# Two-layer attention and routed-expert kernel: the two batches overlapped inside the expert loop, row scales moved off GpSimd, gates by tanh

### Which function is being tuned?

```python
x = x + linear_attention(layernorm(x))            # 16 heads, depthwise conv of width 3, projection
x = x + moe0(layernorm(x))                        # 8 experts, top 2, 128 -> 512 -> 128, exact gelu
x = x + recurrence(layernorm(x))                  # below, scan over the 1024 tokens of a batch
x = x + moe1(layernorm(x))                        # 8 experts, top 2, gelu(gate0) * gate1, 128 -> 2*256 -> 128

# recurrence
r = sigmoid(x @ Wa + ba); i = sigmoid(x @ Wx + bx)
at = sigmoid(Lam) * exp(-r * log(8.0))
bt = sqrt(1.0 - at * at) * (i * x)
y[t] = at[t] * y[t-1] + bt[t]
```

### Which lines change?

- The table of slot tiles gets 24 segments in place of 16: full tiles of batch 0, the one tile per expert in which batch 0 ends, and the rest. All of batch 0's tokens thus lie in the first 23 slot tiles. Tiles 0 to 15 have their table entries from batch 0's counts alone; rows of tiles 9 and later still wait for batch 1's scatters.
- SP reloads batch 0's expert results when tile 23 is sent. Its sums, LayerNorm and first gate products stand in DVE's, PE's and ACT's streams between slot tiles 32 and 38 of layer 0, and in layer 1 its sums stand after slot tiles 36 and 37 and its store follows. Batch 1 comes after the loop.
- PSUM banks are laid out anew: the transposed slot tile has one bank in place of two, and it is made after the up product of the tile ahead of it, no longer before; up products take turns in two banks in place of three.
- Row scales: ACT takes the root of the variance, DVE the reciprocal, and ACT normalizes the rows (`Identity` with scale and bias). Only layer 1's first LayerNorm of batch 0 keeps POOL's `pow` and DVE's normalizing.
- Gates: sigmoid is written as tanh of half the argument; the halves go into the exponentials' scales and biases, and at squared is a second exponential.
- Batch 0's routing in layer 0 comes ahead of batch 1's attention products on PE and DVE.

```diff
-SEGMENTS = 2 * EXPERTS
+PART = BT * TOP
+FIRST = (BT * P * TOP + EXPERTS * (P - 1)) // P
+SEGMENTS = 3 * EXPERTS
...
-LOTS = [(0, EARLY)] + [(j, min(j + 10, SLOT_TILES)) for j in range(EARLY, SLOT_TILES, 10)]
 HELD = 10
-CONSTS = 28
+LOTS = [(0, EARLY), (EARLY, PART)] + [(j, min(j + HELD, SLOT_TILES)) for j in range(PART, SLOT_TILES, HELD)]
...
+        t3_bank = [bank[5], bank[6], bank[0], bank[1]]
+        r_bank = [bank[7], bank[6], bank[2], bank[4]]
+        i_bank = [bank[5], bank[7], bank[3], bank[0]]
+        yT_bank = [bank[5], bank[6], bank[5], bank[6]]
...
                 elif i == 1:
                     pads()
-                    sp.wait_ge(s[f"rows1_{l}"], 1)
                     sp.wait_ge(s[f"scat1_{l}"], 16 * BT * TOP)
                     sp.wait_ge(s[f"pads_{l}"], 16 * EXPERTS)
+                elif i == 2:
...
+        def sp_collect(sp, l, b):
+
+            last = l * SLOT_TILES + (FIRST if b == 0 else SLOT_TILES)
+            for a in range(last - NYS, last):
                 sp.wait_ge(s[f"yo{a % NYS}"], sent(a))
-            for g in range(GROUPS):
+            for g in range(b * BG, (b + 1) * BG):
...
+            lot = sp_rows(sp, 0)
+            for i in range(len(LOTS) - 1):
+                lot(i)
+            sp_collect(sp, 0, 0)
+            lot(len(LOTS) - 1)
+            sp_collect(sp, 0, 1)
+            lot = sp_rows(sp, 1)
+            for i in range(len(LOTS) - 1):
+                lot(i)
+            sp_collect(sp, 1, 0)
+            lot(len(LOTS) - 1)
+            store(0)
+            store(1)
+            sp_collect(sp, 1, 1)
+            store(2)
+            store(3)
...
-        def pool_rstd(pool, l, g):
-            sl = slice(g * TG, (g + 1) * TG)
-            pool.wait_ge(s[f"ve{l}"], g + 1)
-            nc.gpsimd.tensor_tensor(RSTD[:, l, sl], VE[:, l, sl], NEGHALF[:, :], ALU.pow
-                                    ).then_inc(s[f"rstd{l}"], 1)
...
+            pool_scatter(pool, 0, 0)
+            pool_scatter(pool, 0, 1)
+            pool_send(pool, 0, 0, FIRST + 9)
+            pool.wait_ge(s["ve2"], 1)
+            g_.tensor_tensor(RSTD[:, 2, 0:BT], VE[:, 0, :], NEGHALF[:, :], ALU.pow).then_inc(s["rstd2"], 1)
+            pool_send(pool, 0, FIRST + 9, SLOT_TILES)
+            pool_sum(pool, 0, GROUPS - 1)
+            pool_scatter(pool, 1, 0)
+            pool_scatter(pool, 1, 1)
+            pool_send(pool, 1, 0, SLOT_TILES)
+            pool_sum(pool, 1, GROUPS - 1)
...
+        def act_deviation(act, ln, first, end, ready):
+
+            act.wait_ge(s["stats"], ready)
+            nc.scalar.activation(SD[:, ln, first:end], MV[:, ln, first:end, 1], ACT.Sqrt, bias=LNE[:, :]
+                                 ).then_inc(s[f"sd{ln}"], 1)
+
+        def act_norm(act, ln, first, end, n, dst):
+            act.wait_ge(s[f"rs{ln}"], n)
+            for t in range(first, end):
+                nc.scalar.activation(dst(t), X[:, t, :], ACT.Identity, scale=RSTD[:, ln, t:t + 1],
+                                     bias=NB[:, ln, t:t + 1]).then_inc(s[f"norm{ln}"], 1)
...
-            turned_slot(B)
-            for a in range(B, B + SLOT_TILES):
-                if a + 1 < B + SLOT_TILES:
-                    turned_slot(a + 1)
-                gelu(a)
-                if a > B:
-                    weigh(a - 1)
-            weigh(B + SLOT_TILES - 1)
+
+            def steps(first, end):
+                if first == 0:
+                    turned_slot(B)
+                for a in range(B + first, B + end):
+                    if a + 1 < B + SLOT_TILES:
+                        turned_slot(a + 1)
+                    gelu(a)
+                    if a > B:
+                        weigh(a - 1)
+                if end == SLOT_TILES:
+                    weigh(B + SLOT_TILES - 1)
+            return steps
...
+                a_.activation(Q[:, g], r_bank[g][:, :], ACT.Tanh, scale=0.5, bias=HB[:, 0:1]).then_inc(s["r"], 1)
                 act.wait_ge(s["i_ps"], g + 1)
-                a_.activation(K[:, g], bank[4 + g % 2][:, :], ACT.Sigmoid,
-                              bias=COLS[:, C_BX:C_BX + 1]).then_inc(s["i"], 1)
-
-            def decay(groups):
-                for g in groups:
-                    act.wait_ge(s["r"], g + 1)
-                    a_.activation(Q[:, g], Q[:, g], ACT.Exp, scale=-float(np.log(8.0))).then_inc(s["e"], 1)
-
-            def scale_in(groups):
-                for g in groups:
-                    act.wait_ge(s["t2"], g + 1)
-                    a_.activation(XN[:, g * TG:(g + 1) * TG], XN[:, g * TG:(g + 1) * TG],
-                                  ACT.Sqrt, scale=-1.0, bias=ONES[:, 0:1]).then_inc(s["sq"], 1)
+                a_.activation(K[:, g], i_bank[g][:, :], ACT.Tanh, scale=0.5, bias=HB[:, 1:2]).then_inc(s["i"], 1)
...
+            def decay(g):
+                act.wait_ge(s["r"], g + 1)
+                act.wait_ge(s["t3_ps"], g + 1)
+                a_.activation(XN[:, g * TG:(g + 1) * TG], Q[:, g].rearrange("p (t c) -> p t c", t=TG), ACT.Exp,
+                              scale=-LN8, bias=LB[:, 1:2]).then_inc(s["e2"], 1)
+                act.wait_ge(s["e2"], g + 1)
+                a_.activation(Q[:, g], Q[:, g], ACT.Exp, scale=-0.5 * LN8, bias=LB[:, 0:1]).then_inc(s["e"], 1)
+
+            def scale_in(g):
+                act.wait_ge(s["e2"], g + 1)
+                a_.activation(XN[:, g * TG:(g + 1) * TG], XN[:, g * TG:(g + 1) * TG], ACT.Sqrt, scale=-0.25,
+                              bias=QUART[:, :]).then_inc(s["sq"], 1)
...
+            steps = act_ffn(act, 0)
+            steps(0, 35)
             turned_in(0)
+            steps(35, 36)
             turned_in(1)
+            steps(36, 37)
             gates(0)
+            steps(37, SLOT_TILES)
             gates(1)
-            decay((0, 1))
-            scale_in((0, 1))
-            turned_in(2)
-            turned_in(3)
-            gates(2)
-            gates(3)
-            decay((2, 3))
+            decay(0)
+            decay(1)
+            scale_in(0)
+            scale_in(1)
+            n = 4 * TG + 2 * BT + BT
+            act_deviation(act, 3, 0, BT, n + BT)
+            row_norm(3, 0, 1)
             act_turned(act, 1, 0)
             act_turned(act, 1, 1)
             act_second(act, 1, 0)
+            act_deviation(act, 2, BT, TILES, n + 2 * BT)
+            act_norm(act, 2, BT, TILES, 1, lambda t: XN[:, t, :])
+            turned_in(2)
+            turned_in(3)
+            rms(0)
+            gates(2)
+            gates(3)
             act_exps(act, 1, 0)
-            scale_in((2, 3))
+            decay(2)
+            decay(3)
+            scale_in(2)
+            scale_in(3)
+            act_deviation(act, 3, BT, TILES, n + 3 * BT)
+            row_norm(3, 1, 2)
...
-            pe.wait_ge(s[f"w{l}"], 16 * (CHUNKS0 if l == 0 else CHUNKS - CHUNKS0))
-            xpose(B)
-            for a in range(B, B + SLOT_TILES):
-                if a + 1 < B + SLOT_TILES:
-                    xpose(a + 1)
-                up(a)
-                for i, (first, _) in enumerate(LOTS):
-                    if a - B == first:
-                        fetch(i)
-                if a > B:
-                    down(a - 1)
-            down(B + SLOT_TILES - 1)
+            def steps(first, end):
+                if first == 0:
+                    pe.wait_ge(s[f"w{l}"], 16 * (CHUNKS0 if l == 0 else CHUNKS - CHUNKS0))
+                    xpose(B)
+                for a in range(B + first, B + end):
+                    up(a)
+                    if a + 1 < B + SLOT_TILES:
+                        xpose(a + 1)
+                    for i, (at, _) in enumerate(LOTS):
+                        if a - B == at:
+                            fetch(i)
+                    if a > B:
+                        down(a - 1)
+                if end == SLOT_TILES:
+                    down(B + SLOT_TILES - 1)
+            return steps
...
+            steps = pe_ffn(pe, 0)
+            steps(0, 35)
             turned_in(0)
+            steps(35, 36)
             turned_in(1)
+            steps(36, 37)
             gate_products(0)
+            steps(37, SLOT_TILES)
             gate_products(1)
-            turned_in(2)
-            turned_in(3)
             scanned(0)
             scanned(1)
-            gate_products(2)
-            gate_products(3)
-            pe.wait_ge(s["xc"], 2)
-            pe.wait_ge(s["r"], GROUPS)
-            pe.wait_ge(s["i"], GROUPS)
             pe_turn(pe, 1, 0)
             pe_turn(pe, 1, 1)
             pe_logits(pe, 1, 0)
+            turned_in(2)
+            turned_in(3)
+            gate_products(2)
+            gate_products(3)
             pe_rank(pe, 1, 0)
             scanned(2)
             scanned(3)
             pe_turn(pe, 1, 3)
...
+        def ln_scale(v, ln, first, end, n, link):
+
+            v.wait_ge(s[f"sd{ln}"], n)
+            link(nc.vector.reciprocal(RSTD[:, ln, first:end], SD[:, ln, first:end]))
```

(132 more changed lines are left out.)

418 lines of the change are left out of this document (177 added, 241 removed).

### Where does the old version spend its time?

The page is one execution under the profiler, slowest core; times in us unless marked ns, Lnnn a source line. Parts: engine busy times, 40 slices in busy tenths (PEclk is TensorE's granted clock), DMA queues, the critical chain, the costliest instruction groups (busy, mean ns, idle before and its releaser), DMA issues.

```text
span 360.6 us, 6101 instructions
## 1 busy us (share of the span) xinstructions
PE 240.1 (67%) x1648; PEld 218.2 (61%) x1648; DVE 176.5 (49%) x632; ACT 131.2 (36%) x308; POOL 181.9 (50%) x205
## 2 busy tenths in 40 slices
PE   2888888926991899999903656126259499979200
PEld 1667778825891899999902234115249399979200
DVE  4696656356720122222009996895663155545040
ACT  1462120003361365656521737303115156646200
POOL 5440110783577645455425515088777766656420
PEclk9999965585596799999965858555559899999855
DMA  7897000111511422221034000010152333321191
GB/s 211 170 414 302 0 2 0 46 44 46 141 54 51 120 81 67 63 59 36 27 105 127 0 1 2 0 45 30 52 135 90 96 106 90 83 57 40 46 273 39
DMA packets 35826, 30.22 MB, mean 84 GB/s; under 512 B 5038, under 2 KB 31930, under 8 KB 35794
## 3 DMA queue, kind: packets, MB, share of 16 engines
q1 hardware_dynamic: 30672, 21.16, 21.0%
q0 software_dynamic: 4544, 8.47, 7.3%
q10 hardware_dynamic: 578, 0.21, 0.3%
HBM read 18.18 MB, written 12.55 MB: 85 GB/s over the span
## 4 chain that ended last, share of the span: by engine, by line
PE 46%; DVE 16%; issue 11%; POOL 10%; DMA 9%; SPq 3%; ACT 3%; POOLq 1%; DVEq 0%
PE bank L653 18%; PE bank L663 13%; POOL slots L298 6%; PE bank L603 3%; PE bank L646 3%; PE bank L582 3%; DMA BQ<-expert_out 2%; POOL expert_out L306 2%; DVE XN L866 2%; DMA slots<-PBF,SL 2%; DVE ST L854 2%; SPq L234 2%; DMA XS<-slots 2%; POOL RSTD L281 2%; DMA X<-in_x 1%
## 5 line engine op out<-in xcount | busy, mean ns | idle before, releaser
L306 POOL DMA_INDIRECT expert_out<-YS,XS x78 | 76.1, 976 | 53.1 <-ACT YS L461 31.6
L298 POOL DMA_INDIRECT slots<-PBF,SL x64 | 65.2, 1019 | 51.6 <-DVE SL L938 33.5
L653 PE MATMUL bank<-XT,WS 128*128 128x128 f32 x624 | 88.3, 288 | 0.2 <-ACT XT L419 0.2
L653 PEld LDWEIGHTS bank<-XT,WS 128*128 128x128 f32 x624 | 81.6, 204 | 0.6 <-issue 0.6
L663 PE MATMUL bank<-W,H 128*128 x468 | 68.0, 283 | 4.6 <-DVE H L1073 3.8
L1065 DVE COPY WS<-W 128x512 f32 x78 | 36.9, 481 | 67.5 <-PE bank L653 61.8
L663 PEld LDWEIGHTS bank<-W,H 128*128 128x128 f32 x468 | 60.9, 199 | 5.8 <-issue 5.7
L281 POOL TENSOR_TENSOR RSTD<-VE,NEGHALF 128x4 f32<-128x4 f32 x16 | 17.7, 1109 | 43.1 <-DVE VE L861 42.9
L646 PE MATMUL bank<-IDENT,XS 128*128 128x128 f32 x78 | 22.8, 296 | 24.1 <-DMA XS<-slots 13.9
L461 ACT ACTIVATE YS<-bank,XS 128x128 f32<-128x128 f32 x78 | 28.6, 367 | 22.8 <-PE bank L663 20.8
L1073 DVE TENSOR_TENSOR H<-bank,G 128x256 f32<-128x256 f32 x39 | 16.5, 424 | 33.3 <-ACT G L454 24.1
(11 more groups left out here) (183 smaller groups left out, 353.6 us busy)
## 6 DMA issues: line engine op xcount, KB each, us to landing
W<-in_wpack SPq DMA_DIRECT2D x14, 512.0 KB, 10.7
XS<-slots SPq DMA_DIRECT2D x78, 65.0 KB, 2.0
BQ<-expert_out SPq DMA_DIRECT2D x16, 256.0 KB, 4.8
slots<-PAD SPq DMA_DIRECT2D x32, 65.0 KB, 4.0
expert_out<-YS,XS POOLq DMA_INDIRECT x78, 2.2
X<-in_x SPq DMA_DIRECT2D x4, 256.0 KB, 5.3
slots<-PBF,SL POOLq DMA_INDIRECT x64, 2.3
out<-X SPq DMA_DIRECT2D x4, 256.0 KB, 2.5
```

Source lines behind the costliest of these rows:

```text
L298: nc.gpsimd.indirect_dma_start(slots_d[l][:, :], bass.IndirectOffsetOnAxis(SL[:, l, t, k:k + 1], 0), PB[:, k, t, :], None, bounds_check=XR ...
L306: nc.gpsimd.indirect_dma_start(ys_d[l][:, :], bass.IndirectOffsetOnAxis(XS[a % NXS][:, CH:CH + 1].bitcast(i32), 0), YS[a % NYS][:, :], Non ...
L653: last = nc.tensor.matmul(bank[2 + a % 3][:, ks], WS[a % NWS][:, ks], XT[a % 2][:, :], start=True, stop=True)
```

### How fast was the old version?

| what | value |
|---|---|
| time, median of 3 (range) | 363.5 us (362.12 to 364.02) |
| the profiled execution's own time, and its span | 362.4 us, 360.6 us |
| busy: PE / DVE / ACT / POOL | 240.1 / 176.5 / 131.2 / 181.9 us |
| granted TensorE clock, mean of the span | 0.787 |
| up products' matmuls, both layers | 88.3 us, 624 of 288 ns |
| down products' matmuls, both layers | 68.0 us, 468 of 283 ns |
| POOL: result scatters / row scatters | 76.1 us (78) / 65.2 us (64) |
| POOL: row scales by `pow` of 4 columns | 17.7 us, 16 of 1109 ns |
| share of the chain that ended last | PE 46%, DVE 16%, issue 11%, POOL 10%, DMA 9% |

### Faster or slower?

Run time went up by 1.5%.

The changed kernel takes 368.57 us as the median of 4 runs (367.0 to 369.05), the kernel before 362.84 us beside it: a ratio of 1.0147 with a 95% interval of 1.0101 to 1.0193. It is slower by about 1.5%, where 350.5 us was forecast. The profiled execution has a span of 367.1 us, before 360.6.

A forecast was written before the change was run, and what follows sets the result against it. No single busy engine binds: a chain of small steps up to the row scatters between loops, PE in the loops. Terms -11 - 3 + 4 + 4 - 4.5 = -10.5, leaned to -13, gave 350.5 us, range 343 to 360.

The forecast's parts named there:

- start, up to batch 1's slots in layer 0: Layer 0's start: the 3.61 us wait for POOL's row scale goes; with new table loads, 3 us gained.
- layer 0's expert loop, with batch 0's work in it: Layer 0's loop: eight transposes, gate products and switches of ACT's function tables put into it cost 4 us.
- between the loops, up to layer 1's last row scatter: Between the loops: first scatter some 16 us earlier; POOL waits for batch 1's slots, so about 11 us reach layer 1's loop.
- layer 1's expert loop: Layer 1's loop: copy behind the up product, hidden only by the short down product; about 0.13 us a tile, 4 us lost.
- the end: After layer 1's loop: only batch 1 is reloaded and summed, 11.9 us becomes about 6; 4.5 us gained after in-loop sums.
- POOL's scatters no longer interrupted by row scales: POOL's row scatters: no longer interrupted by row scales, reason to lean from -10.5 to -13 us.
- The strongest way to slower: Both expert loops: single bank and later transpose cost 0.4 us in each of 69 tiles, 28 us, about 373 us; slower 0.08.

### Why was the prediction wrong?

The forecast was 350.5 us, 13 us below the kernel before; measured were 368.57 us, 1.5% slower than the kernel before. Term by term, in us, against the spans of the two traces:

| term of the forecast | forecast | measured |
|---|---|---|
| start, up to batch 1's slots in layer 0 | -3 | +3.3 |
| layer 0's expert loop, with batch 0's work in it | +4 | +6.2 |
| between the loops, up to layer 1's last row scatter | -11 | -9.7 |
| layer 1's expert loop | +4 | +10.9 |
| the end | -4.5 | -4.2 |
| POOL's scatters no longer interrupted by row scales | -2.5 | in no stretch of its own |
| sum | -13 | +6.5 |

Two steps failed most, layer 1's loop (6.9 us off) and the start (6.3 us off).

**The main cause** of the changed kernel being slower is that its expert loops transpose the next slot tile behind the up product and no longer ahead of it. ACT's copy of the transposed tile then lies between two up products, with only layer 1's short down product to hide it. Tiles of layer 1 come 1.70 us apart in place of 1.45. With only the transpose put back ahead, the changed kernel took 360.67 us, ratio 0.9944 to the kernel before; with only the transpose put behind in the kernel before, that one rose from 363.22 to 369.97 us. So the line is enough for the loss and, taken back, turns it into a small gain. It does not account for the whole miss: at 360.67 us the kernel is still 10 us above the forecast. The rearranged PSUM banks are not the cause: with the order and the banks of layer 1's loop put back together it took 361.72 us, no less than with the order alone, and the kernel before lost by the order alone with its banks as they were.

**Layer 1's loop: the mechanism was seen, its size was not.** The forecast set the copy, 0.27 us, and its hand-overs against a down product of 0.53 us: 0.13 us a tile, 4 us over 30 tiles. Measured are 0.25 us a tile, 7.5 us over 30. Of the 0.73 us from the transpose to the up product that needs its copy, PE fills 0.11 with the transpose and 0.45 with the down product and stands idle for 0.17; the other 0.07 us are the up product, which takes 0.96 us after that gap in place of 0.89, and which the forecast had no term for. In layer 0 the down product of eight matmuls, 0.89 us, covers the 0.73 us, and tiles stay 1.90 us apart in both orders.

The whole loop grew by 10.9 us (58.64 to 69.55). Putting the order back gave 7.0 of them, some 1.6 of it at a single pair of tiles (hardware section below). The other 3.9 us are stops where a lot of the table begins, a lot being the run of slot tiles whose entries an engine loads into its registers at once. With the order put back, two pairs of tiles there come 2.85 and 3.04, 2.82 and 3.21 us apart, and the kernel before had one such pair (2.72 and 2.76) beside small ones; together what such gaps exceed 1.45 us by is 8.5 us against 4.6. The chain of waits of the changed kernel with the order put back shows one, in order of time (start, us, what; DVEq is DVE's sequencer):

```profile
293.14 0.42 DVE H L1096
293.56 2.01 DVEq L1082
295.57 0.04 issue
```

Line 1082 fills DVE's registers with a lot of the table, and for 2.01 us DVE makes no gate product. Lots begin at tiles 9, 16, 26 and 36 in the changed kernel and at 9, 19 and 29 before, one more. That it is the number of lots that costs was not isolated by a run: the lot that begins at tile 19 cost the kernel before only 0.4 us. The forecast had no term for these stops.

**The start was forecast as 3 us of gain and lost 3.3** (2.1 to 3.3 us over the traces of the variants that share it). The wait of 3.61 us for POOL's row scale did go. But the first products come 2.6 us later (14.58 against 11.97): DVE's first statistics wait for ACT's sigmoid and logarithm, and ACT loads three function tables before its first normalized row, where the kernel before loaded one in this time. Timeline after:

```profile
3.22 1.28 ACT L490 ACT_TABLE_LOAD   x1 [3.22 <-issue]
4.74 1.28 ACT L492 ACT_TABLE_LOAD   x1
7.83 1.28 ACT L416 ACT_TABLE_LOAD   x1 [1.59 <-DVE MV L918]
```

The Trainium skill, page "ScalarE: Activation LUTs", section "What ACT_TABLE_LOAD costs", states 1283 ns for a load, and the trace agrees with 1.28 us for each; the drain of 1380 ns that it adds is not to be seen here. Up to batch 1's slots ACT makes seven such loads, before the change two. Later ACT normalizes eight tiles in 3.19 us, one after the other, where DVE took 2.36 us and, for batch 1, began with the first group of four. With batch 1's attention group put back ahead of the routing, batch 1's slots came 1.6 us earlier and the kernel took 367.72 us; in variants without that change they came up to 1.2 us earlier too, so that order is not the rest. How the loss divides between table loads and slower normalizing was not isolated by a run and stays open.

**Layer 0's loop was forecast to cost 4 us and cost 6.2.** Some 3.9 us are the three last tiles: DVE's copies of weights stand in its stream behind batch 0's row scale, and this waits on POOL for its turn behind a result scatter, so that DVE stands still for 6.22 us; the gate products are 1.7 of the 3.9. The switches of ACT's function tables that the term counted did not occur. Another 2.6 us are stops where lots begin (3.67 and 3.65 us between tiles, before one of 2.85); with the transpose put back ahead they were 3.11 and 3.10, so part of them too comes from the order. With batch 0's work taken out of the loop the changed kernel took 365.53 us, 3 us less.

**Two terms came out near their sizes.** The stretch from layer 0's last result to layer 1's last row scatter shrank by 9.7 us, forecast 11, and batch 1 did become the one that sets the pace: POOL stood idle 7.30 us for its slots. The tail gave 4.2 us, forecast 4.5. The first of these is partly luck of where the line is drawn, since layer 0's last result is not on the way to the slots; from batch 1's slots in layer 0 to the last row scatter of layer 1 the forecast was 7 us of gain, and it was 3.5. The strongest way to slower that was named, the later transpose in the expert loops, is the one that came, at 0.25 us a tile in one layer and not at 0.4 in both.

**What the overlap itself is worth.** With the transpose put back, the kernel took 360.67 us with batch 0's work inside layer 0's loop and 360.07 us with it behind the loop, a difference that the intervals don't resolve. With it behind, DVE is through with its copies of weights some 9 us before PE's loop ends (176.1 against 185), so batch 0's sums and row scales are done under the last tiles in either order. In both kernels the row scale stands at the same fixed place among POOL's result scatters; a kernel with it elsewhere was not run, so what the overlap could earn at best stays open.

### What carries over to other kernels?

In a loop in which one engine's result goes through another and comes back, count the whole way (0.73 us here for a copy of 0.28) against the work that stands between, stage by stage: the same reordering cost a steady tile nothing in the layer with a down product of 0.89 us and 0.25 us in the one with 0.45. A rearrangement that is made only to save a bank should be tried by itself first; here the bank could be saved at the old order with one more wait (360.67 us). Work moved into a loop earns little if its engine reached it under the last tiles anyway, and one small step on an engine whose stream is full (a row scale of 1.7 us) holds up all that waits in order behind it, here 6.22 us of DVE. To judge such a move by taking it out, look where the small steps that stay in the other streams then stand: with batch 0's work behind the loop, POOL waited 6.61 us for a row scale with results queued behind it.

### What did the runs show of the hardware?

- Filling ten registers of DVE from a table in SBUF held DVE's stream for 2.01 us, and the next tile came 1.40 us late (2.85 us against 1.45). Two tiles on, where PE fills its own registers, one came 1.59 us late (3.04); how much of that is the filling no row separates.
- A stop can cost more than its own length by the clock that follows it. In the changed kernel's layer 1 PE waited 1.81 us for DVE, and from 305 to 307 us the granted clock was 0.50, the lower of its two levels (1.2 and 2.4 GHz). Two tiles there came 4.62 and 1.98 us apart, the same two with the transpose put back ahead 3.04 and 1.45, without a fall. The down product of four matmuls shows it, in its matmuls' time at the low level (0.61 us at the full one):

```profile
304.14 0.89 PE L718 MATMUL bank<-W,H 128*128 x4 [1.81 <-DVE H L1094]
...
306.75 1.06 PE L718 MATMUL bank<-W,H 128*128 x4
```

- Gates by tanh needed no function table beside gelu: in layer 0's loop ACT runs Gelu, Tanh, Tanh and Gelu with no load between, and the first load after the loop is for the exponential (193.22 us). After a root, a single load before Tanh (221.68 us) serves the exponentials that follow too, as the Trainium skill says in "ScalarE: Activation LUTs", section "Table sets: the hidden batching unit", of exp and tanh. The forecast had counted switches of tables in the loop.
- An `Identity` with scale and bias of a 128x128 tile took ACT about 0.40 us (3.19 us for eight), and DVE's subtract and multiply of eight such tiles in the kernel before 2.36 us.
